# Router rows in an encoder kernel: the second copy is copied from the first, and a group's eight scatters are issued together

## The chip, the cores and the metric

The kernel runs on one core of a Trainium2 chip. The core has five engines that run their own instruction streams and meet at semaphores: TensorE (PE), VectorE (DVE), ScalarE (ACT), GpSimd (POOL) and SyncE (SP, which issues most transfers here). The time is device microseconds (us) of one execution; a kernel's figure is the median of its runs.

## The reference, cut to what matters

Four blocks follow one another over 64 sequences of 128 tokens of width 128, each with a layer norm in front and a residual behind it. The change lies where the first block's output is prepared for the second, a mixture of experts with two experts per token:

```python
x = x + L0_xattn(layernorm(x), fside, ctx, ctx)      # 16 heads, keys from fside (128) and ctx (120)
x = x + L0_ffn(layernorm(x))                         # below
x = x + L1_xattn(layernorm(x), ctx, ctx)             # 16 heads, 120 keys
x = x + L1_ffn(layernorm(x))                         # small adapters, two of eight per token

def L0_ffn(h):                                       # h: 8192 tokens x 128
    q, k, v = split(h @ wqkv.T, 3)                   # 8 numbers each
    logits = einsum('ej,j->e', softmax(q[:, None] * k[None, :]), v)
    top, idx = top_k(logits, 2); scores = softmax(top)
    # a token's output: the sum over its two experts of
    # score * ((silu(a) * g) @ w2[e].T),  a, g = split(h @ w1[e].T)
```

## The kernel before, in words

The 64 sequences are worked on in 16 groups (`NG`) of 4 sequences. The first attention layer is a pipeline over steps g = -4 to 17, written out in full; in step g each engine runs its own fixed list of pieces for groups g+3 (input), g+2 (keys and queries), g+1 (row maxima), g (attention), g-1 and g-2 (router). A step has eight units u; PE, ACT and DVE walk through the units and their places, and POOL and SP have a list per step. What orders the work is these lists alone: an engine that waits for a semaphore holds all that stands behind it in its list.

The router of a group normalises the group's 4 x 128 output rows (`normalise`, L1053), multiplies them by `wqkv` on PE, and forms on DVE, spread over the next step's units, the two experts, their scores and a destination row for each (`form_slots`, ready at place (5, 1), L1145). A token's normalised row is then sent twice to a table in HBM, once for each of its two experts: `scatter` (L1227) issues four indirect DMAs for one copy k, each with 128 rows of 132 numbers. The 132 are the row, its score and its token's number; as score and number differ between the two copies, `xn` holds two full copies, `xn[p][:, k]`, in two buffers p by the group's parity. Before the change both copies are computed by the same four `tensor_scalar` instructions each.

When all 16 groups are through, the scatters' landing ends the layer, and a second phase runs 135 tiles of 128 table rows through the experts. The second attention layer and the adapters follow; the change does not touch them.

The lines on which the prediction rests are POOL's list in step g, from L464 to L492: scatter of copy 0 of group g-3, the bias on x (L473), the deviation (L1223, L1225) and the normalisation of copy 0 of group g-1, scatter of copy 1 of group g-3, the normalisation of x of group g+3 (L486), the normalisation of copy 1 of group g-1. In front of them stand the splits of keys (L412 to L418) and queries and the copy of the context (L457), which is used below to mark where a step begins on POOL.

Of the kernel before, what the change touches and what calls it, by code (L numbers as in the profile page):

```python
# [7 lines left out]
I32 = mybir.dt.int32  # L8
# [76 lines left out]
def attention_layer(nc, x_in, x_out, side_t_in, ctx_in, ctx_t_in, layer, consts, route, stacks, ys=None, expert_w=None,  # L85
# [85 lines left out]
    with ExitStack() as c:  # L171
# [234 lines left out]
        def _(pool):  # L406
# [30 lines left out]
            def step(g):  # L437
# [3 lines left out]
                if first:  # L441
# [18 lines left out]
                    if later:  # L460
                        emptied(pool, g2, "QP")
                        wait_apart(pool, k_split, g2.n + (1 if KP_FIRST else 0), passed)
                        split([qf[:]], q_parts, q_split, (g2.n - 1) * 4 + (2 if KP_FIRST else 0))
                    late = g.n < NG  # L464
                    if g.n <= NG and (g + -3).exists:
                        rt.scatter(pool, g + -3, 0)
                    if g.n == NG:
                        rt.scatter(pool, g + -3, 1)
                    if g.exists:
# [5 lines left out]
                    if (g + -1).exists:  # L475
                        rt.deviation(pool, g + -1)
                    if (g + -1).exists and late:
                        rt.normalise(pool, nc.gpsimd, g + -1, 0)
                    if late and (g + -3).exists:
                        rt.scatter(pool, g + -3, 1)  # L480
                    if g3.exists:
                        pool.wait_ge(rstd_ready, g3.n + 1)
                        wait(pool, misc_filled, job_done(g2, "XT"))
                    if g3.exists and g3.n > 0:
# [3 lines left out]
                        last.then_inc(normed, 1)  # L488
                    if (g + -2).exists and g.n >= NG:
                        for k in range(TOP):  # L490
                            rt.scatter(pool, g + -2, k)
                    if (g + -1).exists and late:  # L492
                        rt.normalise(pool, nc.gpsimd, g + -1, 1)
                else:
# [26 lines left out]
            if first:  # L521
                for p in range(2):
                    nc.gpsimd.memset(rt.xn[p][:, :, :, D:ROW], 0.0)
                fill_rest(0)
                pool.wait_ge(route.consts_loaded, 48)
# [92 lines left out]
        def _(dve):  # L618
# [141 lines left out]
            def step(g):  # L760
# [8 lines left out]
                for u in range(UPS):  # L769
# [17 lines left out]
                    if first and (g.n, u) == (NG, 4):  # L787
                        for k in range(TOP):
                            rt.normalise(dve, nc.vector, g + -1, k)
                if first and g.n == -2:  # L790
# [185 lines left out]
REGION = TOKENS + S  # L976
ROW = D + 4
TILES = TOKENS * TOP // S + E - 1
TILE_COLUMNS = (TILES + S - 1) // S
# [17 lines left out]
class Router:  # L997
# [5 lines left out]
    def __init__(self, nc, c, route, sem, out_t, passed, emptied):  # L1003
# [4 lines left out]
        self.stats, self.mv, self.rstd = sb("stats", [S, GB, 6]), sb("mv", [S, GB, 2]), sb("rstd", [S, GB])  # L1008
        self.xn = two(lambda p: sb(f"xn{p}", [S, TOP, GB, ROW]))
        self.xnT, self.qkv = sb("xnT", [D, GB * S]), sb("qkv", [S, GB, 3 * E])  # L1010
# [14 lines left out]
             "e2_ready", "hits_ready", "slot_ready", "order", "copied"))  # L1025
        self.scattered = two(lambda p: two(lambda k: sem(f"R_scattered{p}{k}")))

# [11 lines left out]
    def statistics(self, dve, g, part):  # L1039
# [3 lines left out]
        if part < 2:  # L1043
            for b in range(2 * part, 2 * part + 2):
                self.nc.vector.bn_stats(self.stats[:, b], self.out_t[g.par][:, b]).then_inc(self.stats_ready, 1)
        else:
            wait_apart(dve, self.stats_ready, (g.n + 1) * GB, self.passed)
            wait(dve, self.copied, g.n)
            for b in range(GB):
                last = self.nc.vector.bn_aggr(self.mv[:, b], self.stats[:, b])  # L1050
            last.then_inc(self.aggregated, 1)

    def normalise(self, eng, vec, g, k):  # L1053
        eng.wait_ge(self.rstd_ready, g.n + 1)

        wait(eng, self.scattered[g.par][k], g.pair * GB * 16)
        for b in range(GB):
            last = vec.tensor_scalar(self.xn[g.par][:, k, b, 0:D], self.out_t[g.par][:, b], self.mv[:, b, 0:1],  # L1058
                                     self.rstd[:, b:b + 1], ALU.subtract, ALU.mult)
        last.then_inc(self.copied if k else self.normed, 1)  # L1060

# [60 lines left out]
    def form_slots(self, dve, g, part):  # L1122
# [16 lines left out]
        else:  # L1139
            self.after(dve, g, "slots")  # L1140
            v.tensor_copy(self.xn[g.par][:, 0, :, D], self.g0[:])
            v.tensor_tensor(self.xn[g.par][:, 1, :, D], self.e2[:], self.g0[:], ALU.mult)
            v.tensor_scalar(self.xn[g.par][:, :, :, D + 1].bitcast(I32), self.route.row_i[:], float(g.n * TOP * GB * S),
                            None, ALU.add)
# [49 lines left out]
    def fill(self, pe, g, name, misc):  # L1194
        mm = self.nc.tensor.matmul
        if name == "RX":
            pe.wait_ge(self.normed, g.n + 1)
            for b in range(GB):
                last = self.nc.tensor.transpose(misc[:, b * S:(b + 1) * S], self.xn[g.par][:, 0, b, 0:D], self.route.ident[:])
        elif name == "RQ":  # L1200
# [19 lines left out]
    def deviation(self, pool, g):  # L1220
        wait(pool, self.copied, g.n)
        wait_apart(pool, self.aggregated, g.n + 1, self.passed)
# [4 lines left out]
    def scatter(self, pool, g, k):  # L1227
        pool.wait_ge(self.slot_ready, g.n + 1)
        pool.wait_ge(self.copied, g.n + 1)
        for b in range(GB):  # L1230
            self.nc.gpsimd.indirect_dma_start(  # L1231
                out=self.route.xs, out_offset=bass.IndirectOffsetOnAxis(ap=self.slot[g.par][:, b, k:k + 1], axis=0),
                in_=self.xn[g.par][:, k, b], in_offset=None).then_inc(self.scattered[g.par][k], 16)

    def scattering_done(self, pool):
        for p in range(2):
            for k in range(TOP):
                pool.wait_ge(self.scattered[p][k], NG // 2 * GB * 16)

# [545 lines left out]
```

## Time and profile before

| what | us |
|---|---|
| median of 3 runs (1623.03 to 1643.1) | 1626.54 |
| the profiled execution, its own time | 1615.89 |
| its span, first to last instruction | 1614.2 |
| PE busy | 1385.0 |
| DVE busy | 1088.4 |
| ACT busy | 874.5 |
| POOL busy | 868.6 |

The span is 1.7 us shorter than the profiled execution's own time, which lies 10.65 us under the median. PE is busy for 86% of the span, so a place where all engines stand still is worth looking for; the first attention layer ends at about 733 us, the experts' phase at about 1045 us. Sums over the whole span mix four phases; the rows further down are of the first layer, step by step. An engine's busy time counts a matrix multiplication that runs at half clock as long as it takes, so a slow stretch shows as busy.

### The profile page before, as it was taken

What the parts mean: (1) busy time and instruction counts of PE and PEld (TensorE: products, weight loads), DVE (VectorE), ACT (ScalarE), POOL (GpSimd) and SP (SyncE); (2) the same over time, 40 slices, a digit from 0 to 9 for tenths busy, and PEclk for the clock granted to TensorE, in tenths of its full rate; (3) what the DMA queues carried; (4) which work ended last, traced back from release to release, by engine and by line L of the source; (5) the groups of instructions that cost most, each with busy time, mean ns of one, the idle gap of its engine ahead of it and who ended that gap; (6) DMA issues with size and microseconds to landing.
All of it is one profiled execution on the core that took longest, in us unless ns stands there. A gap on an engine that the chain in (4) does not pass through costs nothing. (4 is left out here: it accounts for less than half of the span.)

```text
span 1614.2 us, 46512 instructions
## 1 busy us (share of the span) xinstructions
PE 1385.0 (86%) x16805; PEld 1123.3 (70%) x16805; DVE 1088.4 (67%) x3395; ACT 874.5 (54%) x1634; POOL 868.6 (54%) x1021
## 2 busy tenths in 40 slices
PE   1799889898899888836999999738999999979998
PEld 0478666676676666625999999715777777757776
DVE  6778777777777776442655544447888888757776
ACT  1367656656566564614666655414666666634444
POOL 4457677777777774544666666534445444112221
PEclk9899999998999898857999999957999999979999
DMA  6677666665665552042222222178989987412221
GB/s 182 190 226 217 206 182 182 182 182 174 175 193 175 175 164 67 26 157 58 61 63 65 63 63 58 49 188 235 251 253 264 261 255 228 143 47 66 78 73 52
DMA packets 183990, 239.30 MB, mean 148 GB/s; under 512 B 37744, under 2 KB 147184, under 8 KB 176608
## 3 DMA queue, kind: packets, MB, share of 16 engines
q1 hardware_dynamic: 164608, 209.51, 43.1%
q0 software_dynamic: 13024, 25.91, 6.5%
q8 instruction: 131, 2.15, 0.6%
q10 hardware_dynamic: 6144, 1.06, 0.4%
q14 instruction: 83, 0.68, 0.1%
HBM read 148.34 MB, written 87.00 MB: 146 GB/s over the span
## 5 line engine op out<-in xcount | busy, mean ns | idle before, releaser
L708 DVE TENSOR_REDUCE L_neg_max<-L_ps_mx 128x2 f32<-128x496 f32 (+1 forms) x768 | 495.6, 661 | 178.8 <-PE L_ps_mx L865 136.3
L587 ACT ACTIVATE L_p<-L_ps_sc 120x512 f32<-120x512 f32 (+1 forms) x768 | 421.1, 599 | 285.3 <-PE L_ps_sc L852 258.4
L865 PE MATMUL L_ps_mx<-stack_k,stack_q 118*128 118x248 bf16 (+1 forms) x2048 | 307.6, 254 | 54.9 <-DMA stack_q<-L_q_rows 24.4
L852 PE MATMUL L_ps_sc<-stack_q,stack_k 122*120 122x128 bf16 (+1 forms) x3072 | 312.1, 226 | 23.2 <-DMA stack_q<-L_mT 12.1
L852 PEld LDWEIGHTS L_ps_sc<-stack_q,stack_k 122*120 122x120 bf16 (+1 forms) x3072 | 248.0, 126 | 90.0 <-issue 43.8
L885 PE MATMUL L_ps_o<-L_p,L_v 120*9 120x128 f32 (+1 forms) x6144 | 243.3, 282 | 23.0 <-issue 19.7
L865 PEld LDWEIGHTS L_ps_mx<-stack_k,stack_q 118*128 118x128 bf16 x2048 | 151.5, 102 | 107.8 <-DVE L_neg_max L708 47.3
L885 PEld LDWEIGHTS L_ps_o<-L_p,L_v 120*9 120x9 f32 (+1 forms) x6144 | 149.7, 92 | 77.3 <-issue 55.0
L1440 DVE TENSOR_TENSOR M_hT<-M_act_a,M_ps_g 128x384 f32<-128x384 f32 x135 | 74.9, 555 | 127.4 <-issue 90.9
L1231 POOL DMA_INDIRECT routed_in<-R_xn,R_slot x128 | 127.0, 992 | 39.9 <-issue 31.8
L1363 POOL DMA_INDIRECT routed_out<-M_y,M_x x135 | 132.0, 978 | 27.8 <-issue 24.0
L1409 ACT COPY M_w<-stack_k 128x768 f32 x135 | 112.1, 832 | 54.2 <-PE M_ps_g L1386 28.0
L1386 PE MATMUL M_ps_a<-M_xT,M_w 128*128 128x128 f32 x810 | 113.5, 277 | 0.0
L1386 PE MATMUL M_ps_g<-M_xT,M_w 128*128 128x128 f32 x810 | 113.2, 276 | 0.0
L1359 POOL COPY M_w<-stack_q 128x384 f32 x135 | 67.9, 503 | 83.6 <-PE M_ps_y L1395 71.6
L1395 PE MATMUL M_ps_y<-M_w,M_hT 128*128 128x128 f32 x810 | 112.6, 275 | 0.0
L1414 ACT ACTIVATE M_act_a<-M_ps_a 128x384 f32<-128x384 f32 x135 | 66.2, 490 | 85.3 <-PE M_ps_a L1386 76.8
L412 POOL TENSOR_TENSOR L_rem<-L_kf,L_k_parts_sb 128x512 f32<-128x512 f32 (+1 forms) x30 | 36.8, 1227 | 138.7 <-ACT L_k_parts_sb L552 138.1
L412 POOL TENSOR_TENSOR L_rem<-L_qf,L_q_parts_sb 128x512 f32<-128x512 f32 x30 | 34.8, 1160 | 137.0 <-ACT L_q_parts_sb L547 137.0
L1058 POOL TENSOR_SCALAR R_xn<-L_out,R_mv,R_rstd 128x128 f32<-128x128 f32 x120 | 94.3, 793 | 17.5 <-DMA routed_in<-R_xn,R_slot 16.9
L1386 PEld LDWEIGHTS M_ps_g<-M_xT,M_w 128*128 128x128 f32 x810 | 101.9, 193 | 0.0
L1386 PEld LDWEIGHTS M_ps_a<-M_xT,M_w 128*128 128x128 f32 x810 | 101.9, 193 | 0.0
(193 smaller groups left out, 2393.9 us busy)
## 6 DMA issues: line engine op xcount, KB each, us to landing
L_q_rows<-L_q_parts_sb SPq DMA_DIRECT2D x192, 192.0 KB, 4.0
stack_q<-L_q_rows SPq DMA_DIRECT2D x192, 192.0 KB
stack_k<-L_k_rows SPq DMA_DIRECT2D x96, 372.0 KB
stack_k<-L_k_rows SPq DMA_DIRECT2D x96, 180.0 KB
L_k_rows<-L_k_parts_sb SPq DMA_DIRECT2D x32, 372.0 KB
M_x<-routed_in SPq DMA_DIRECT2D x135, 66.0 KB
x<-L_out SPq DMA_DIRECT2D x32, 256.0 KB
L_x<-routed_out POOLq DMA_DIRECT2D x32, 256.0 KB
```

The costliest lines, as they stand in the source:

```text
L587: nc.scalar.activation(p_t[t][u % 2][:, quarter * 4 * S:(quarter + 1) * 4 * S], ps_sc[n % NSC][0:KEYS[t], :], ACT.Exp).then_inc(sc_read, 1)
L708: nc.vector.tensor_reduce(neg_max[:, b, kk * HPB:(kk + 1) * HPB], v, AX.X, ALU.max, negate=True).then_inc(max_read, 1)
L852: last = mm(ps_sc[n % NSC][0:KEYS[t], j * S:(j + 1) * S], k_st[p][:, b // 2, h, b % 2, k0:k0 + KEYS[t]], q_st[p][:, b // 2, h, b % 2], sta ...
L865: last = mm(ps_mx[i % NMX][:, j * NK:(j + 1) * NK], q_st[p][0:TERM_TOP, b // 2, h, b % 2], k_st[p][0:TERM_TOP, b // 2, h, b % 2], start=Tr ...
L885: last = mm(ps_o[r:r + DH + 1, col:col + S], v_t[t][p][:, b, h, :], p_t[t][u % 2][:, j * S:(j + 1) * S], start=(t == 0), stop=(t == NT - 1))
L1058: last = vec.tensor_scalar(self.xn[g.par][:, k, b, 0:D], self.out_t[g.par][:, b], self.mv[:, b, 0:1], self.rstd[:, b:b + 1], ALU.subtract, ...
L1231: self.nc.gpsimd.indirect_dma_start(out=self.route.xs, out_offset=bass.IndirectOffsetOnAxis(ap=self.slot[g.par][:, b, k:k + 1], axis=0), i ...
L1363: nc.gpsimd.indirect_dma_start(out=ys, out_offset=bass.IndirectOffsetOnAxis(ap=token_row, axis=0), in_=y_t[ts % NY][:], in_offset=None).th ...
L1386: last = nc.tensor.matmul(out[:, k * S:(k + 1) * S], w1[th % NW][:, half + k * 128:half + (k + 1) * 128], xT[p][:], start=True, stop=True)
L1395: last = nc.tensor.matmul(ps_y[p][:, 0:D], hT[p][:, k * S:(k + 1) * S], w2[ty % NW][:, k * D:(k + 1) * D], start=(k == 0), stop=(k == FC - 1))
L1409: nc.scalar.copy(w1[tw % NW][:], w1_all[:, bass.ds(e_w * W1, W1)]).then_inc(w1_ready, 1)
L1440: nc.vector.tensor_tensor(hT[p][:], act_a[p][:], ps_g[p][:, 0:FC * S], ALU.mult).then_inc(hT_ready, 1)
```

## The change: what it does

Three things change on POOL, in the first layer alone. Copy 1 of a group's rows is no longer computed from the layer's output but copied from copy 0 by one instruction (`copy_rows`). The two scatters of a group stand together, as eight DMAs, at the end of the step's list. And they belong to group g-2, so that a group is sent in the step in which its destinations are formed, where before it was sent one step later (the last two groups were sent as now). Waits that guarded the statistics' buffers ask for copy 0 alone (`normed`), and the DVE piece that writes scores and token numbers into the rows waits for `copied`.

```diff
@@ POOL, step g, first layer
-                    late = g.n < NG
-                    if g.n <= NG and (g + -3).exists:
-                        rt.scatter(pool, g + -3, 0)
-                    if g.n == NG:
-                        rt.scatter(pool, g + -3, 1)
                     if g.exists:
 
                         pool.wait_ge(normed, g.n + 1)
@@
                     if (g + -1).exists:
                         rt.deviation(pool, g + -1)
-                    if (g + -1).exists and late:
-                        rt.normalise(pool, nc.gpsimd, g + -1, 0)
-                    if late and (g + -3).exists:
-                        rt.scatter(pool, g + -3, 1)
+                    if (g + -1).exists and g.n < NG:
+                        rt.normalise(pool, nc.gpsimd, g + -1)
+                        rt.copy_rows(pool, nc.gpsimd, g + -1)
                     if g3.exists:
                         pool.wait_ge(rstd_ready, g3.n + 1)
                         wait(pool, misc_filled, job_done(g2, "XT"))
@@
                         last.then_inc(normed, 1)
-                    if (g + -2).exists and g.n >= NG:
+                    if (g + -2).exists:
                         for k in range(TOP):
                             rt.scatter(pool, g + -2, k)
-                    if (g + -1).exists and late:
-                        rt.normalise(pool, nc.gpsimd, g + -1, 1)
@@ DVE, step NG, unit 4
-                        for k in range(TOP):
-                            rt.normalise(dve, nc.vector, g + -1, k)
+                        rt.normalise(dve, nc.vector, g + -1)
+                        rt.copy_rows(dve, nc.vector, g + -1)
@@ Router.statistics
             wait_apart(dve, self.stats_ready, (g.n + 1) * GB, self.passed)
-            wait(dve, self.copied, g.n)
+            wait(dve, self.normed, g.n)
@@ Router
-    def normalise(self, eng, vec, g, k):
+    def normalise(self, eng, vec, g):
         eng.wait_ge(self.rstd_ready, g.n + 1)
 
-        wait(eng, self.scattered[g.par][k], g.pair * GB * 16)
+        wait(eng, self.scattered[g.n % XN_RING][0], g.n // XN_RING * GB * 16)
+        rows = self.xn[g.n % XN_RING]
         for b in range(GB):
-            last = vec.tensor_scalar(self.xn[g.par][:, k, b, 0:D], self.out_t[g.par][:, b], self.mv[:, b, 0:1],
+            last = vec.tensor_scalar(rows[:, 0, b, 0:D], self.out_t[g.par][:, b], self.mv[:, b, 0:1],
                                      self.rstd[:, b:b + 1], ALU.subtract, ALU.mult)
-        last.then_inc(self.copied if k else self.normed, 1)
+        last.then_inc(self.normed, 1)
+
+    def copy_rows(self, eng, vec, g):
+        rows = self.xn[g.n % XN_RING]
+        eng.wait_ge(self.normed, g.n + 1)
+        wait(eng, self.scattered[g.n % XN_RING][1], g.n // XN_RING * GB * 16)
+        vec.tensor_copy(rows[:, 1, :, 0:D], rows[:, 0, :, 0:D]).then_inc(self.copied, 1)
@@ Router.form_slots, last part
             self.after(dve, g, "slots")
+            dve.wait_ge(self.copied, g.n + 1)
@@ Router.deviation
-        wait(pool, self.copied, g.n)
+        wait(pool, self.normed, g.n)
```

`XN_RING` is 2, so `g.n % XN_RING` is the parity as before.

On POOL a step of the middle of the first layer reads before, from the last split of the queries to the first split of the next group's keys (`R_xn` the router's rows, `L_xn` the input's, `L_x` the residual with its bias, `routed_in` the table in HBM):

```order
L418 TENSOR_TENSOR L_q_parts_sb<-L_rem,L_q_parts_sb 128x512
L1231 DMA routed_in<-R_xn,R_slot 67584x132 x4
L473 TENSOR_TENSOR L_x<-L_x,C_bias_bc 128x512
L1223 TENSOR_SCALAR R_rstd<-R_mv 128x4
L1225 TENSOR_TENSOR R_rstd<-R_rstd,C_half_neg 128x4
L1058 TENSOR_SCALAR R_xn<-L_out,R_mv,R_rstd 128x128 x4
L1231 DMA routed_in<-R_xn,R_slot 67584x132 x4
L486 TENSOR_SCALAR L_xn<-L_x,L_mv,L_rstd 128x128 x4
L1058 TENSOR_SCALAR R_xn<-L_out,R_mv,R_rstd 128x128 x4
L412 TENSOR_TENSOR L_rem<-L_kf,L_k_parts_sb 128x4x128
```

and with the change:

```order
L418 TENSOR_TENSOR L_q_parts_sb<-L_rem,L_q_parts_sb 128x512
L468 TENSOR_TENSOR L_x<-L_x,C_bias_bc 128x512
L1224 TENSOR_SCALAR R_rstd<-R_mv 128x4
L1226 TENSOR_TENSOR R_rstd<-R_rstd,C_half_neg 128x4
L1052 TENSOR_SCALAR R_xn<-L_out,R_mv,R_rstd 128x128 x4
L1060 COPY R_xn<-R_xn 128x4x128
L480 TENSOR_SCALAR L_xn<-L_x,L_mv,L_rstd 128x128 x4
L1232 DMA routed_in<-R_xn,R_slot 67584x132 x8
L412 TENSOR_TENSOR L_rem<-L_kf,L_k_parts_sb 128x4x128
```

The two rows of four DMAs became one of eight behind `L_xn`, and the second normalisation one copy. At the layer's end, from step 15's normalisation of copy 0 on, POOL reads before

```order
L1058 TENSOR_SCALAR R_xn<-L_out,R_mv,R_rstd 128x128 x4
L1231 DMA routed_in<-R_xn,R_slot 67584x132 x4
L1058 TENSOR_SCALAR R_xn<-L_out,R_mv,R_rstd 128x128 x4
L1231 DMA routed_in<-R_xn,R_slot 67584x132 x8
L1223 TENSOR_SCALAR R_rstd<-R_mv 128x4
L1225 TENSOR_TENSOR R_rstd<-R_rstd,C_half_neg 128x4
L1231 DMA routed_in<-R_xn,R_slot 67584x132 x16
```

and with the change

```order
L1052 TENSOR_SCALAR R_xn<-L_out,R_mv,R_rstd 128x128 x4
L1060 COPY R_xn<-R_xn 128x4x128
L1232 DMA routed_in<-R_xn,R_slot 67584x132 x8
L1224 TENSOR_SCALAR R_rstd<-R_mv 128x4
L1226 TENSOR_TENSOR R_rstd<-R_rstd,C_half_neg 128x4
L1232 DMA routed_in<-R_xn,R_slot 67584x132 x16
```

The eight DMAs ahead of the last deviation are those of group 13 in both; before, they are issued in step 16, and with the change in step 15.

## Rows read from the trace of the kernel before

**Rows 1.** The page: the span and the busy time of each engine.

```profile
span 1614.2 us, 46512 instructions
PE 1385.0 (86%) x16805; PEld 1123.3 (70%) x16805; DVE 1088.4 (67%) x3395; ACT 874.5 (54%) x1634; POOL 868.6 (54%) x1021
```

**Rows 2.** Windows: stretch, its length, busy us (x instructions), granted clock, DMA share, GB/s.

```profile
core 0: us, PE busy (x) PEld busy (x) DVE busy (x) ACT busy (x) POOL busy (x), PEclk, DMA share, GB/s
145.01:178.51 33.50, 32.24 (x522) 26.00 (x521) 30.15 (x97) 24.34 (x51) 21.87 (x26) 1.00 0.70 203
178.51:584.27 405.76, 364.31 (x5197) 280.08 (x5195) 302.69 (x943) 244.61 (x499) 298.85 (x330) 0.93 0.61 180
```

**Rows 3.** Timeline of POOL over one step: start, us, instruction, [idle before <-releaser].

```profile
253.63 1.17 POOL L412 TENSOR_TENSOR L_rem<-L_kf,L_k_parts_sb 128x512 f32<-128x512 f32 x1 [6.72 <-ACT L_k_parts_sb L552]
...
260.38 0.60 POOL L457 COPY L_v<-L_ctx 120x512 f32<-120x512 f32 x1
...
264.72 1.10 POOL L1231 DMA_INDIRECT routed_in<-R_xn,R_slot  x1 [0.16 <-issue]
...
268.67 0.96 POOL L1231 DMA_INDIRECT routed_in<-R_xn,R_slot  x1 [0.30 <-issue]
...
276.23 1.09 POOL L1231 DMA_INDIRECT routed_in<-R_xn,R_slot  x1 [0.17 <-issue]
...
280.17 0.96 POOL L1231 DMA_INDIRECT routed_in<-R_xn,R_slot  x1 [0.30 <-issue]
281.18 3.14 POOL L486 TENSOR_SCALAR L_xn<-L_x,L_mv,L_rstd 128x128 f32<-128x128 f32 x4
284.31 3.27 POOL L1058 TENSOR_SCALAR R_xn<-L_out,R_mv,R_rstd 128x128 f32<-128x128 f32 x4
```

**Rows 4.** Windows of 3.6 us, without scatters and in two scatter stretches; then behind one.

```profile
149.40:153.00 3.60, 3.60 (x66) 3.09 (x62) 3.53 (x15) 1.64 (x5) 2.95 (x4) 1.00 1.11 343
267.30:270.90 3.60, 1.90 (x16) 0.49 (x14) 1.45 (x5) 0.69 (x2) 3.16 (x4) 0.96 1.11 344
278.80:282.40 3.60, 2.02 (x38) 1.20 (x27) 1.35 (x2) 1.38 (x3) 3.13 (x4) 1.00 0.63 208
270.00:275.00 5.00, 4.56 (x36) 3.29 (x39) 3.12 (x9) 2.99 (x6) 4.26 (x6) 0.66 0.89 259
```

**Rows 5.** Timeline of PE in the step that has no scatters.

```profile
165.30 0.40 PE L852 MATMUL L_ps_sc<-stack_q,stack_k 122*128 122x128 bf16 x4 [0.40 <-DMA stack_q<-L_mT]
...
166.40 0.39 PE L865 MATMUL L_ps_mx<-stack_k,stack_q 118*128 118x248 bf16 x2 [0.70 <-DMA stack_q<-L_q_rows]
```

**Rows 6.** Timelines in step 16: eight scatters in a row, PE and ACT beside them.

```profile
686.53 1.06 POOL L1231 DMA_INDIRECT routed_in<-R_xn,R_slot  x1 [0.17 <-issue]
...
695.49 0.95 POOL L1231 DMA_INDIRECT routed_in<-R_xn,R_slot  x1 [0.30 <-issue]
...
689.98 1.04 PE L885 MATMUL L_ps_o<-L_p,L_v 128*9 128x128 f32 x16 [0.68 <-ACT L_p L587]
...
698.04 0.58 ACT L614 COPY L_o_sb<-L_ps_o 128x512 f32<-128x512 f32 x1 [7.81 <-remote]
```

**Rows 7.** Timelines in step 16: the next eight scatters, PE and ACT beside them.

```profile
711.11 1.08 POOL L1231 DMA_INDIRECT routed_in<-R_xn,R_slot  x1 [3.02 <-DVE R_slot L1145]
...
719.21 0.25 PE L1212 MATMUL L_misc<-R_hits,C_ones 128*128 128x8 bf16 x4
...
720.17 0.96 POOL L1231 DMA_INDIRECT routed_in<-R_xn,R_slot  x1 [0.31 <-issue]
...
721.13 0.19 ACT L1183 COPY R_ranks<-L_misc 128x40 f32<-128x40 f32 x1 [5.91 <-remote]
```

**Rows 8.** Timelines of POOL and DVE in the step without scatters.

```profile
149.16 1.27 POOL L473 TENSOR_TENSOR L_x<-L_x,C_bias_bc 128x512 f32<-128x512 f32 x1
...
155.47 3.12 POOL L486 TENSOR_SCALAR L_xn<-L_x,L_mv,L_rstd 128x128 f32<-128x128 f32 x4
...
156.35 0.35 DVE L1145 CAST R_slot<-R_slot_f 128x8 uint32<-128x8 f32 x1
```

More of the change, by code:

```diff
@@ L521, in _ @@
             if first:
-                for p in range(2):
-                    nc.gpsimd.memset(rt.xn[p][:, :, :, D:ROW], 0.0)
+                for rows in rt.xn:
+                    nc.gpsimd.memset(rows[:, :, :, D:ROW], 0.0)
                 fill_rest(0)
@@ L977 @@
 ROW = D + 4
+XN_RING = 2
 TILES = TOKENS * TOP // S + E - 1
@@ L1008, in __init__ @@
         self.stats, self.mv, self.rstd = sb("stats", [S, GB, 6]), sb("mv", [S, GB, 2]), sb("rstd", [S, GB])
-        self.xn = two(lambda p: sb(f"xn{p}", [S, TOP, GB, ROW]))
+        self.xn = [sb(f"xn{i}", [S, TOP, GB, ROW]) for i in range(XN_RING)]
         self.xnT, self.qkv = sb("xnT", [D, GB * S]), sb("qkv", [S, GB, 3 * E])
@@ L1025, in __init__ @@
              "e2_ready", "hits_ready", "slot_ready", "order", "copied"))
-        self.scattered = two(lambda p: two(lambda k: sem(f"R_scattered{p}{k}")))
+        self.scattered = [two(lambda k: sem(f"R_scattered{i}{k}")) for i in range(XN_RING)]
     CHAIN = ("products", "max", "weighted", "reciprocals", "logits", "top", "top_index", "index", "picked",
@@ L1140, in form_slots @@
             self.after(dve, g, "slots")
-            v.tensor_copy(self.xn[g.par][:, 0, :, D], self.g0[:])
-            v.tensor_tensor(self.xn[g.par][:, 1, :, D], self.e2[:], self.g0[:], ALU.mult)
-            v.tensor_scalar(self.xn[g.par][:, :, :, D + 1].bitcast(I32), self.route.row_i[:], float(g.n * TOP * GB * S),
+            dve.wait_ge(self.copied, g.n + 1)
+            v.tensor_copy(self.xn[g.n % XN_RING][:, 0, :, D], self.g0[:])
+            v.tensor_tensor(self.xn[g.n % XN_RING][:, 1, :, D], self.e2[:], self.g0[:], ALU.mult)
+            v.tensor_scalar(self.xn[g.n % XN_RING][:, :, :, D + 1].bitcast(I32), self.route.row_i[:], float(g.n * TOP * GB * S),
                             None, ALU.add)
@@ L1198, in fill @@
             for b in range(GB):
-                last = self.nc.tensor.transpose(misc[:, b * S:(b + 1) * S], self.xn[g.par][:, 0, b, 0:D], self.route.ident[:])
+                last = self.nc.tensor.transpose(misc[:, b * S:(b + 1) * S], self.xn[g.n % XN_RING][:, 0, b, 0:D], self.route.ident[:])
         elif name == "RQ":
@@ L1232, in scatter @@
                 out=self.route.xs, out_offset=bass.IndirectOffsetOnAxis(ap=self.slot[g.par][:, b, k:k + 1], axis=0),
-                in_=self.xn[g.par][:, k, b], in_offset=None).then_inc(self.scattered[g.par][k], 16)
+                in_=self.xn[g.n % XN_RING][:, k, b], in_offset=None).then_inc(self.scattered[g.n % XN_RING][k], 16)
     def scattering_done(self, pool):
-        for p in range(2):
+        for i in range(XN_RING):
             for k in range(TOP):
-                pool.wait_ge(self.scattered[p][k], NG // 2 * GB * 16)
+                pool.wait_ge(self.scattered[i][k], len(range(i, NG, XN_RING)) * GB * 16)
 ROUTE_STAGES = {
```

## The prediction

> **What bounds the kernel now.** I read the page first: PE is busy for 86% of the span, POOL for 54% [rows 1]. The change touches POOL in the first layer alone, so I then cut that layer at POOL's copy of the context (L457), which stands once in every step, and asked for the windows. The step from 145.01 us (g = 2) is the last one without scatters and has all other work of the router: 33.50 us, PE busy for 32.24, clock 1.00. The ten steps behind it (g = 3 to 12) take 405.76 us, 40.58 each, at a clock of 0.93, with as many matrix multiplications (5197, against 522 in one step) [rows 2]. So a step with scatters costs 7.08 us more. POOL is not what grew too long: in front of the keys' split it stands idle for 6.72 us, waiting for ACT [rows 3].
>
> The timeline of POOL shows where a step's scatters lie: four are issued from 264.72 to 269.63 us, four from 276.23 to 281.13, 4.9 us each [rows 3]. The windows beside them show what the other engines do then. Without scatters PE issues 66 multiplications in 3.6 us while the transfer engines are full (DMA share 1.11). In the first four's later part it issues 16 in the same length and at the same DMA share, with DVE busy for 1.45 us of 3.60 and ACT for 0.69; in the second four's it issues 38 at a share of 0.63 [rows 4]. The transfers' load alone is therefore not it: the loss stands where scatters are issued. Behind the first four the mean clock of 5.0 us is 0.66, which is a spell at 1.2 GHz, after PE had been nearly idle [rows 4].
>
> I split the 7.08 us. The step without scatters holds 0.40 + 0.70 = 1.10 us in which PE waits for transfers into its stacks [rows 5]; a longer step hides these, so the step's own work is 32.4 us and the loss 8.18. The spell at half clock costs 0.34 x 5.0 = 1.7 of it. The rest, 6.48 us, are the two stalls, 3.24 us each, so a row of four loses its 4.9 us of issue less 1.66.
>
> **The change part by part.**
>
> *The copy.* Removed are four normalisations on POOL, 3.27 us, and added is one copy of 128x512 numbers. Its nearest row is the copy of 120x512 in 0.60 us [rows 3]; an addition of this size, which reads two inputs, bounds it from above with 1.27 [rows 8]. POOL gains 2.0 to 2.7 us per step, I take 2.7. All of it lies beside POOL's 6.72 us of idle time: 0 on the path, and nothing less, as the keys' split waits for ACT. On DVE, in step 16, four of eight normalisations become one copy, under 1 us either way, once: 0.
>
> *Scatters at the list's end.* Counted on the step without scatters: x's normalisation ends at 158.59, the copy ahead of it pushes that to 159.2, and the destinations are ready at 156.70 [rows 8]. So the eight go out at once, without a wait, from 159.2 to about 169.1, as eight took from 686.53 to 696.44, 9.91 us [rows 6]. Behind them on POOL stands only the keys' split of the next step. Before, POOL's last piece ended at 287.58, 27.2 us after the copy of the context at 260.38 [rows 3]; now it ends 169.1 - 145.0 = 24.1 us after it. No one waits longer for POOL. The first four leave the stretch in which SP's queue is full; that is worth nothing to PE by itself, since it runs undisturbed through such a stretch when there are no scatters [rows 4].
>
> *What eight in a row cost.* This decides. In step 16 eight stand in a row today: PE ends its multiplications at 691.02, ACT, which takes their result, starts at 698.04, behind 7.81 us of idle time, 1.6 us after the last scatter was issued [rows 6]. That is 7.0 us lost, though the experts' weights are loaded in the same stretch. By the rule of the fours, issue less 1.66, it would be 9.91 - 1.66 = 8.2. The second eight there lose less: the result of 719.46 is taken at 721.13, 1.7 us late, but few results pass between engines in that stretch [rows 7]. Bounds: 3.2 (a row of eight stalls as long as one of four) and 8.2; I take 7.5, between the two nearest values, 7.0 and 8.2. The clock falls once, as now: 1.7, at least 0 and at most twice that, 3.4.
>
> *Sum.* A full step becomes 32.4 + 7.5 + 1.7 = 41.6 us, 1.0 more than 40.58. Scatters of this kind stand in 13 steps (g = 3 to 15); I take the last three, which have less other work, like the rest: 13 x 1.0 = +13. As groups are sent one step earlier, g = 2 gets eight as well: 41.6 - 33.5 = +8. And the eight at 686.53 in step 16 belong to group 13, which now goes in step 15: the 7.0 us in which ACT stood still there are gone, and PE and DVE go on only after ACT, so -7. Together +14: 1615.89 + 14 = 1630. The profiled execution lies 10.65 us under the median of the runs shown, so on their scale 1641.
>
> A rule that speaks against all this stands in the Trainium skill, page "SBUF — State Buffer", section "SBUF: two separate sides": a DMA cannot be slowed by a compute instruction, and vice versa; only the port that VectorE and GpSimd share can make them wait. By it neither the scatters' place nor their grouping would reach PE or ACT, and the time would be that of the first rival. The trace differs: 16 multiplications where 66 run otherwise.
>
> **The rivals.**
>
> *Grouping is free.* Each scatter costs its share, 6.48 us per eight, however they are grouped. For it: the fours lose with full and with half-full queues. Against it: the free 1.66 us, which a row of eight has once and two rows of four have twice. The full step stays at 40.6, g = 2 gets +7, step 16 gives 7 back: 1616, or 1627 on the runs' scale. The same comes out if the stalls' cause is not the scatters' issue at all.
>
> *A row stalls once (faster).* If a row has one stall of 3.2 us whatever its length, the step is 32.4 + 3.2 + 1.7 = 37.3: 13 x -3.3 = -43, g = 2 +4, step 16 -7: -46, 1570, or 1580 on the runs' scale, -2.9%. For it: the second eight in step 16, with 1.7 us. Against it: the 7.0 us of the first.
>
> *One long stall costs the clock more (slower).* Place: from unit 6 into the next step's first units, where PE would now be held for 8.2 us in one piece instead of twice 3.2. If the spell at half clock behind it grows with the stall and costs 3.4 us, the step is 32.4 + 8.2 + 3.4 = 44.0: 13 x 3.4 = +44, g = 2 +10.5, step 16 -7: +48, 1664, or 1675, +3.0%. It passes 2% from a step of 42.9 us on (14 x 2.3 = 32). For it: PE is the bound of these steps, and nothing hides a stall. Against it: 3.4 us is in no row; the spell that rows show cost 1.7.
>
> **How the numbers follow.** My forecast, 7.0 to 8.2 us per eight with the clock as now, has 41% and lies from 1634 to 1651; grouping is free 25%, 1618 to 1634; the clock 20%, 1652 to 1690; a row stalls once 12%, 1572 to 1604; that POOL's list slips and the keys come late 2%, over 1675. A measurement of this kernel tells about 2%, 32 us, from no change: faster 0.12, same 0.66, slower 0.22. The range from 1600 to 1674 leaves out nearly all of the faster rival and the upper half of the slower one, some 20%. The predicted time is that of the likeliest case, 1641.
>
> **What the changed profile would show.** Windows cut at the copy of the context: steps of g = 3 to 12 at about 41.6 us, and g = 2 no longer 33.5 but as long as they. POOL's timeline: one copy of about 0.6 us, eight scatters right behind the normalisation of x, and still over 5 us of idle time in front of the keys' split. A window over the step's first half, where the first four stood, with the clock at 1.00 and some 18 multiplications per us; one over the later 7 us of the eight scatters with a third of that or less. In step 16 ACT no longer stands still for 7.81 us. The size is wrong if the ten full steps take under 39 us or over 43 each; the reason is wrong if PE stalls outside the scatters' stretch, or if POOL no longer waits in front of the keys' split.

## The result, and the profile after

The changed kernel takes 1641.09 us (median of 34 runs, 1625.91 to 1649.15), the kernel before 1627.39 in the same number of runs (1608.41 to 1643.1): a ratio of 1.0095 (95% interval 1.0073 to 1.0116; so with all ratios below), slower by a little under one per cent. Its profiled execution took 1640.92 us; the page begins so (the answer to [rows 1]):

```profile
span 1639.2 us, 46480 instructions
PE 1395.2 (85%) x16805; PEld 1123.6 (69%) x16805; DVE 1088.1 (66%) x3392; ACT 876.1 (53%) x1634; POOL 830.4 (51%) x976
```

POOL has 38 us less to do, and the span is 25 us longer. The windows of the changed kernel, cut at the copy of the context as in [rows 2] (length, busy us and instructions by engine, granted clock, DMA share, GB/s), are those of step g = 2 and of the ten steps g = 3 to 12:

```profile
147.82:188.91 41.09, 36.35 (x523) 27.60 (x522) 30.12 (x97) 24.34 (x51) 27.49 (x32) 0.92 0.60 179
188.91:602.14 413.23, 367.37 (x5197) 278.16 (x5195) 301.55 (x943) 246.40 (x499) 271.93 (x299) 0.90 0.60 177
```

Step g = 2 has become as long as the others, 41.09 us against 33.50. The ten full steps take 41.32 each against 40.58, at a clock of 0.90 against 0.93. In between, POOL's timeline of one step (start, length, instruction, idle time before it) answers to [rows 3]:

```profile
230.73 0.60 POOL L457 COPY L_v<-L_ctx 120x512 f32<-120x512 f32 x1
...
241.25 0.61 POOL L1060 COPY R_xn<-R_xn 128x512 f32<-128x512 f32 x1
241.85 3.16 POOL L480 TENSOR_SCALAR L_xn<-L_x,L_mv,L_rstd 128x128 f32<-128x128 f32 x4
245.18 1.11 POOL L1232 DMA_INDIRECT routed_in<-R_xn,R_slot  x1 [0.18 <-issue]
...
254.21 0.96 POOL L1232 DMA_INDIRECT routed_in<-R_xn,R_slot  x1 [0.30 <-issue]
265.38 1.16 POOL L412 TENSOR_TENSOR L_rem<-L_kf,L_k_parts_sb 128x512 f32<-128x512 f32 x1 [10.21 <-ACT L_k_parts_sb L544]
```

The copy takes 0.61 us, the eight scatters stand right behind x's normalisation and end 24.4 us after the copy of the context, and POOL then waits 10.21 us for ACT, longer than the 6.72 of before. Windows of the same step show where the time lies (the answer to [rows 4]):

```profile
230.73:245.18 14.45, 14.29 (x251) 12.02 (x253) 13.94 (x44) 9.83 (x22) 12.94 (x17) 1.00 0.84 254
247.60:254.60 7.00, 4.11 (x36) 1.87 (x36) 2.45 (x4) 2.12 (x5) 5.20 (x6) 0.71 0.57 178
250.70:253.20 2.50, 1.78 (x21) 0.66 (x20) 0.42 (x1) 0.84 (x2) 1.89 (x3) 0.50 0.43 147
256.70:260.70 4.00, 4.00 (x29) 3.00 (x29) 3.63 (x10) 2.44 (x5) 0.00 (x0) 0.50 0.23 48
260.70:263.20 2.50, 2.50 (x47) 1.96 (x47) 2.05 (x5) 1.66 (x5) 0.00 (x0) 0.98 0.70 229
```

Up to the first scatter PE issues 251 multiplications in 14.45 us, 17.4 per us, at full clock. In 7.0 us beside the scatters it issues 36, 5.1 per us, while DVE is busy for 2.45 us of 7.00 and ACT for 2.12. The granted clock falls to 0.50, its level of 1.2 GHz, inside the stall, and PE, fully busy again from 256.7 on, works 4.0 us more at that level. PE's timeline in the stall shows what a held engine looks like; the last line is the same work once the stall is over:

```profile
252.36 1.10 PE L877 MATMUL L_ps_o<-L_p,L_v 128*9 128x128 f32 x4 [0.57 <-issue]
253.80 1.09 PE L877 MATMUL L_ps_o<-L_p,L_v 128*9 128x128 f32 x4 [0.34 <-issue]
255.24 1.11 PE L877 MATMUL L_ps_o<-L_p,L_v 120*9 120x128 f32 x3 [0.35 <-issue]
...
260.74 1.07 PE L877 MATMUL L_ps_o<-L_p,L_v 128*9 128x128 f32 x32
```

It issues four multiplications in 1.1 us, then stops for 0.34 us with no releaser that the profile could name (`issue`: the engine waited for nothing that the profile shows), and so on; behind the stall 32 of them go through in 1.07 us. The three engines go on together: PE starts at 252.36, 253.80, 255.24 and 256.69 us, ACT at 252.40 and 255.27, DVE at 253.82 and 256.72, so in steps of 1.44 us. Code loading is not what holds them in this step: from 247 to 257 us no queue of instruction fetches moved a packet.

At the layer's end the last scatter of all is issued at 742.36 us, where before it was 731.91 (POOL's timelines, the changed kernel first, then the one before):

```profile
742.36 0.96 POOL L1232 DMA_INDIRECT routed_in<-R_xn,R_slot  x1 [0.30 <-issue]
```

```profile
731.91 0.96 POOL L1231 DMA_INDIRECT routed_in<-R_xn,R_slot  x1 [0.31 <-issue]
```

So the layer accounts for 10.5 us of the 25 by which the two profiles differ. Most of the rest, 13.0 us, lies in the experts' phase, in which nothing was changed: 297.2 us from its first tile's multiplication to the last's before, 310.2 after. Whether that belongs to the change is taken up below by profiling both kernels once more.

### The profile page after: what moved, and what is told of

It reads as the page before. It is cut to its first block and busy times, and to the rows that moved or that the text cites. A ratio compares the mean times of both kernels' runs of the same rounds, so it can differ in the third digit from the quotient of the medians.

```text
span 1639.2 us, 46480 instructions
## 1 busy us (share of the span) xinstructions
PE 1395.2 (85%) x16805; PEld 1123.6 (69%) x16805; DVE 1088.1 (66%) x3392; ACT 876.1 (53%) x1634; POOL 830.4 (51%) x976
## 5 line engine op out<-in xcount | busy, mean ns | idle before, releaser
L857 PE MATMUL L_ps_mx<-stack_k,stack_q 118*128 118x248 bf16 (+1 forms) x2048 | 311.5, 257 | 52.5 <-DMA stack_q<-L_q_rows 24.6
L877 PE MATMUL L_ps_o<-L_p,L_v 120*9 120x128 f32 (+1 forms) x6144 | 251.2, 283 | 28.6 <-issue 24.3
L1396 PEld LDWEIGHTS M_ps_y<-M_w,M_hT 128*128 128x128 f32 x810 | 101.3, 192 | 0.2 <-DVE M_hT L1441 0.2
```

The source lines that it names most:

```text
L857: last = mm(ps_mx[i % NMX][:, j * NK:(j + 1) * NK], q_st[p][0:TERM_TOP, b // 2, h, b % 2], k_st[p][0:TERM_TOP, b // 2, h, b % 2], start=Tr ...
L877: last = mm(ps_o[r:r + DH + 1, col:col + S], v_t[t][p][:, b, h, :], p_t[t][u % 2][:, j * S:(j + 1) * S], start=(t == 0), stop=(t == NT - 1))
L1396: last = nc.tensor.matmul(ps_y[p][:, 0:D], hT[p][:, k * S:(k + 1) * S], w2[ty % NW][:, k * D:(k + 1) * D], start=(k == 0), stop=(k == FC - 1))
```

## The experiments

The theory to be tested is the prediction's: scatters issued in a row hold the other engines, for about their issue less 1.66 us, so eight in a row cost a little more than twice four. Its rivals: the copy is what costs; the lag or the place in the step is what costs; each scatter costs the same however they are grouped.

**The copy alone, the scatters alone.** First run: the copy, with the scatters as before, four in front of the bias and four in front of x's normalisation.

```diff
+                    if g.n <= NG and (g + -3).exists:
+                        rt.scatter(pool, g + -3, 0)
...
+                    if late and (g + -3).exists:
+                        rt.scatter(pool, g + -3, 1)
...
+                        rt.copy_rows(pool, nc.gpsimd, g + -1)
```

> The copy in place of the second normalisation, with the scatters in the order and the groups of the kernel before (two rows of four per step, a group three steps behind). Theory (POOL has idle time in front of the keys' split, the copy is free): 1627 us as the kernel before, ratio 0.997 to 1.003, ten full steps (g = 3 to 12) 40.6 us each. Rival (the copy itself, or the wait of the scores for it, is what the change costs): 1641, ratio 1.009, steps of 41.3.

Measured: 1624.89 us, ratio 1.001 (0.9967 to 1.0052). The window of its ten full steps:

```profile
181.00:586.29 405.29, 362.73 (x5197) 277.92 (x5195) 303.20 (x943) 244.15 (x499) 273.62 (x300) 0.94 0.60 181
```

40.53 us a step: POOL has 25 us less to do in this stretch (273.62 against 298.85) and nobody is faster for it. Second run: the scatters as changed, with copy 1 normalised as before.

```diff
-        vec.tensor_copy(rows[:, 1, :, 0:D], rows[:, 0, :, 0:D]).then_inc(self.copied, 1)
+        for b in range(GB):
+            last = vec.tensor_scalar(rows[:, 1, b, 0:D], self.out_t[g.par][:, b], ...)
+        last.then_inc(self.copied, 1)
```

> The scatters as in the changed kernel (eight in a row at the list's end, two steps behind), but copy 1 is normalised by four instructions of its own as before. Theory (the row of eight is what costs): 1641 as the changed kernel, ratio 1.007 to 1.012, full steps 41.3 us. Rival (the copy is what costs): 1627.

Measured: 1642.9 us, ratio 1.0127 (1.0056 to 1.0197), 41.96 us a full step. The slowdown comes with the scatters and without the copy. (The step is 0.4 to 0.6 us longer than the changed kernel's in its two profiles; why is open.)

**Shorter rows.** In the next two a step's eight scatters are spread over POOL's list: copy 1 of group g-3 ahead of and inside the router's normalisation, copy 0 of group g-2 inside and behind x's normalisation.

```diff
+EARLY = {'q': 1, 'bias': 1, 'dev': 1, ('n', 1): 1}
+LATE = {('x', 0): 1, ('x', 1): 1, ('x', 3): 1, 'end': 1}
```

```diff
+EARLY = {'q': 2, ('n', 1): 2}
+LATE = {('x', 0): 2, 'end': 2}
```

The names are the pieces behind which so many scatters are issued: the queries' split, the bias, the deviation, an instruction of the router's normalisation (n) or of x's (x), the copy at the end.

> Changed kernel, but the eight scatters of a step are issued one at a time, with 0.6 to 1.6 us of POOL's other work between two of them (copy 1 of group g-3 ahead of and in the router's normalisation, copy 0 of group g-2 in the normalisation of x and behind it). Theory of the prediction (a row of scatters stalls the others for its issue less a free 1.66 us): a single scatter takes 0.98 us and stalls nothing, the full step falls to 33 to 35 us, 13 steps gain 6 to 8 each: 1530 to 1560, ratio 0.94 to 0.96. Rival, grouping is free (each scatter costs 0.81 us wherever it stands): step 40.6, 1625, ratio 1.00. Rival, each row of scatters has a stall of its own of 3 us: steps over 50 us.

> As singles, but in four rows of two scatters, 2.4 to 4 us of POOL's other work between them. Theory (issue less 1.66 us): a row of two issues for 2.25 us and loses 0.6, four of them 2.4 and the clock as before 1.7 or less: step 35 to 36.5, 13 steps gain 4 to 5.5: 1560 to 1580, ratio 0.96 to 0.97. Rival, grouping is free: 1625, ratio 1.00.

Measured: singles 1566.49 us, ratio 0.9662 (0.9594 to 0.973); pairs 1580.78, ratio 0.9736 (0.9672 to 0.9801). The windows of their ten full steps, singles first:

```profile
181.43:534.86 353.43, 322.56 (x5197) 260.92 (x5195) 308.85 (x943) 242.70 (x499) 278.47 (x299) 1.00 0.68 207
```

```profile
178.53:554.03 375.50, 329.20 (x5197) 263.43 (x5195) 304.07 (x943) 244.43 (x499) 275.92 (x300) 1.00 0.65 195
```

35.34 and 37.55 us a step, both at full clock. That a scatter has one price however they are grouped is out. Both steps are longer than expected, though. Counted from the prediction's 32.4 us a row of two costs (37.55 - 32.4) / 4 = 1.3 us, where the rule gave 0.6, and single scatters still cost something; but no run comes down to 32.4, and from the shortest step below, 34.06, it is 0.9. Part of what singles have left over is another wait, which the timeline of PE names:

```profile
267.69 0.63 PE L1225 MATMUL L_misc<-C_ident,R_xn 128*128 128x128 f32 x4 [1.25 <-POOL R_xn L1075]
```

Four scatters ahead of and inside the router's normalisation make its rows late, and PE waits 1.25 us for them.

**Place and lag held fixed.** The next kernel is the changed one with one edit: the same eight scatters of the same group, two of them behind each of the four instructions of x's normalisation. The second is singles with only two scatters, in place of four, ahead of the end of the router's normalisation.

```diff
                         for b in range(GB):
                             last = nc.gpsimd.tensor_scalar(xn[:, b], ...)
+                            if (g + -2).exists:
+                                rt.scatter(pool, g + -2, b // 2, (b % 2 * 2, b % 2 * 2 + 1))
```

```diff
+EARLY = {'bias': 1, 'dev': 1, ('n', 3): 1, ('x', 0): 1}
+LATE = {('x', 1): 1, ('x', 2): 1, ('x', 3): 1, 'end': 1}
```

> Changed kernel with one edit: the same eight scatters of the same group (two steps behind), issued as four rows of two inside the normalisation of x, one of its four instructions (0.79 us) ahead of each row. Theory (it is the length of the row): four rows of two lose 1.0 to 1.3 us each as in pairs, the full step is 36.4 to 37.6 us in place of 41.3, 1570 to 1585, ratio to the kernel before 0.967 to 0.977. Rival (the lag of two steps or the place at the list's end is what costs): 1641, steps of 41.

> As singles, but only two single scatters stand ahead of the router's normalisation in place of four; in singles PE stands idle for 1.25 us in a step, waiting for POOL's normalised rows. Theory (a single scatter costs 0.3 us or less, that wait is what is left): step 34.2 us in place of 35.5, 13 x -1.25 = -16: 1550, ratio 0.956. Rival (another wait takes its place): 1566, ratio 0.966.

Measured: split4 1587.85 us, ratio 0.9781 (0.9705 to 0.9856); late 1555.93, ratio 0.9567 (0.9489 to 0.9645). The windows of the ten full steps, split4 first:

```profile
183.15:549.64 366.49, 340.87 (x5197) 269.44 (x5195) 298.85 (x943) 242.52 (x499) 275.83 (x300) 0.97 0.67 200
```

```profile
180.23:524.23 344.00, 327.31 (x5198) 260.07 (x5197) 305.63 (x944) 240.15 (x500) 281.18 (x299) 1.00 0.71 213
```

36.65 and 34.40 us. Lag, group and number of scatters of split4 are the changed kernel's, and 4.7 us a step are gone: neither the lag nor the end of the list is what costs. Its time came out 3 us above what was expected. In late the wait for the normalised rows is gone and the step is 0.94 us shorter, of 1.25 that the wait had; in its place PE waits 6.0 us in the ten steps for transfers into `stack_q`, for which it did not wait in singles. The whole came out 6 us above the 1550 expected.

**Bytes, and place.** One execution each. The first writes 4 numbers per row in place of 132, into a table of 4 columns; the experts take the other 128 from a fixed place, so that only the first layer can be compared. The second issues the eight behind the queries' split.

```diff
-                out=self.route.xs, ...  in_=self.xn[g.n % XN_RING][:, k, b], ...
+                out=self.route.xs, ...  in_=self.xn[g.n % XN_RING][:, k, b, D:ROW], ...
```

```diff
+                    if g.n <= NG and (g + -3).exists:
+                        for k in range(TOP):
+                            rt.scatter(pool, g + -3, k)
                     if g.exists:
                         ...                                 # the bias on x
```

> Changed kernel, but a scatter writes only the last 4 of a row's 132 numbers, into a table of 4 columns, so the number of DMAs and of rows stays and the bytes fall to 3%. The experts' phase takes the other 128 numbers from a fixed place, so only the first layer is compared. Theory (the issue of row after row is what stalls the others, not the bytes): steps of g = 3 to 12 still 40 to 42 us. Rival (the bytes that the scatters write are what holds the others): steps of 33 to 36 us.

> Changed kernel, but the row of eight stands right behind the queries' split, where the first row of four stood before and the transfer queues are full, for a group three steps behind. Theory (the length of the row decides, not the place): full steps 40 to 43 us, as the changed kernel's 41.3, with the stall from 2.3 us behind the first scatter to 1.5 us behind the last. Rival (the full queues make the stall longer): steps over 44 us. Rival (at this place other work covers the stall): under 39.

The windows of the ten full steps, thin first:

```profile
186.17:600.22 414.05, 368.34 (x5197) 281.83 (x5195) 301.68 (x943) 246.20 (x499) 272.15 (x300) 0.88 0.56 164
```

```profile
183.64:608.89 425.25, 366.95 (x5197) 279.80 (x5195) 301.82 (x943) 244.26 (x499) 271.40 (x300) 0.89 0.57 172
```

41.40 us with 3% of the bytes: what holds the engines is not the amount of data. The number of scatters, of their rows and of their packets (256 a step) is the same in both kernels, so which of these it goes with is not shown. 42.52 us in the stretch where SP's queue is full: the place adds about 1 us to 9, no more (early took 1658.03 us).

**Is it the row, or the time?** All of this could mean that a scatter must follow another directly, or that it follows too soon. One tiny POOL instruction ahead of each of the changed kernel's eight scatters tells these apart.

```diff
         for b in range(GB):
+            self.nc.gpsimd.tensor_scalar(self.pause[:, i], self.route.half_neg[:], EPS, None, ALU.add)
             self.nc.gpsimd.indirect_dma_start(...)
```

> Changed kernel, with one tiny POOL instruction (4 numbers per partition, 0.24 us in the profile) ahead of each of the eight scatters at the list's end, so that a scatter is issued every 1.5 to 1.7 us in place of every 1.27. Theory (what counts is the time between two scatters; at 1.9 us and more, as in late, nothing is lost): between the two, steps of 36 to 40 us, 1570 to 1620. Rival (any instruction between two scatters ends the row): steps of 34.5, 1555. Rival (a row of eight is one row as long as POOL does no work of some length): 41.3, 1641.

Measured: 1623.23 us, ratio 0.9971 (0.9949 to 0.9994). POOL's timeline, PE's beside its end, and the window of the ten full steps:

```profile
275.38 1.11 POOL L1236 DMA_INDIRECT routed_in<-R_xn,R_slot  x1 [0.17 <-issue]
276.53 0.25 POOL L1235 TENSOR_SCALAR R_pause<-C_half_neg 128x4 f32<-128x4 f32 x1
276.96 1.03 POOL L1236 DMA_INDIRECT routed_in<-R_xn,R_slot  x1 [0.18 <-issue]
...
285.84 1.03 POOL L1236 DMA_INDIRECT routed_in<-R_xn,R_slot  x1 [0.17 <-issue]
```

```profile
282.82 0.28 PE L844 MATMUL L_ps_sc<-stack_q,stack_k 122*128 122x128 bf16 x2 [0.26 <-issue]
286.72 0.57 PE L857 MATMUL L_ps_mx<-stack_k,stack_q 118*128 118x248 bf16 x2 [3.62 <-DVE L_neg_max L700]
```

```profile
180.08:587.25 407.17, 352.72 (x5197) 273.98 (x5195) 300.97 (x943) 243.43 (x499) 295.08 (x380) 0.92 0.61 180
```

No scatter follows another directly any more, one starts every 1.48 us in place of 1.27, and the step is 40.72 us, 0.6 to 0.9 less than with the plain row. The rival that any instruction ends the row is out, and so is the middle course that I expected (36 to 40 us): at 1.48 us nearly all of the step's loss is still there, at the 1.87 us and more of singles and late nearly none of it is left. (Outside the ten steps the pauses gave more: step g = 2 takes 37.37 us in place of 41.09, and by the two ratios the whole run is 1.2% under the changed kernel's.) The stall has another shape, though. With stops of over 0.7 us counted, in which none of PE, DVE and ACT starts anything, the changed kernel's first stop comes 2.2 to 3.1 us behind the first scatter's start, and others follow. Here the engines run on for longer, and in nine of ten steps there is one stop of 2.9 to 3.7 us, from 6.1 to 8.3 us behind the first start on; in the step shown that is from 282.9 us to 285.85.

**Time alone.** The last kernel issues the changed kernel's eight scatters one by one: four behind the instructions of x's normalisation, four behind three tiny instructions (PAUSES) each. Where there is no x to normalise, at the layer's end, all eight stand behind such pauses.

```diff
+                            if (g + -2).exists:
+                                rt.scatter(pool, g + -2, 0, [b])
...
+                        for b in range(GB):
+                            rt.scatter(pool, g + -2, 1, [b], PAUSES)
```

> Changed kernel with the same eight scatters of the same group two steps behind, one at a time: four behind the four instructions of x's normalisation (0.79 us each), four behind three tiny POOL instructions each, so that about 2.1 us lie between the starts of two scatters, as in late, but without other scatters ahead of the router's normalisation. Theory (the time between two scatters decides, whatever POOL does in it): steps of 34 to 34.8 us as in late, and the end of the layer 7 us shorter than there, as no group waits for step 16: 1540 to 1556, ratio 0.948 to 0.957. Rival (tiny instructions do not end a row, as in pause8 at 1.5 us): the last four act as a row, 3 us more per step, steps of 37 to 38, 1590, ratio 0.98. Rival (POOL's list now ends too late for the keys' split): no idle time in front of it, steps over 36.

Measured: 1547.67 us, ratio 0.9503 (0.9441 to 0.9565), faster than both kernels, and the lowest time here (its interval overlaps that of late). POOL's timeline, the window of the ten full steps, and that of a row of eight at the layer's end, issued from 568.14 to 582.50 us with pauses alone:

```profile
228.44 1.12 POOL L1247 DMA_INDIRECT routed_in<-R_xn,R_slot  x1 [0.17 <-issue]
229.62 0.79 POOL L480 TENSOR_SCALAR L_xn<-L_x,L_mv,L_rstd 128x128 f32<-128x128 f32 x1
230.60 1.04 POOL L1247 DMA_INDIRECT routed_in<-R_xn,R_slot  x1 [0.18 <-issue]
...
238.71 1.05 POOL L1247 DMA_INDIRECT routed_in<-R_xn,R_slot  x1 [0.16 <-POOL R_pause L1244]
239.80 0.56 POOL L1244 TENSOR_SCALAR R_pause<-C_half_neg 128x1 f32<-128x1 f32 x3
240.52 1.05 POOL L1247 DMA_INDIRECT routed_in<-R_xn,R_slot  x1 [0.17 <-POOL R_pause L1244]
...
243.63 1.17 POOL L412 TENSOR_TENSOR L_rem<-L_kf,L_k_parts_sb 128x512 f32<-128x512 f32 x1
```

```profile
180.97:521.58 340.61, 324.11 (x5197) 260.03 (x5195) 302.02 (x943) 240.49 (x499) 306.13 (x420) 1.00 0.72 215
568.14:582.50 14.36, 13.07 (x235) 10.89 (x233) 9.74 (x27) 10.73 (x23) 12.96 (x29) 1.00 0.12 38
```

34.06 us a step, at full clock, with starts as close as 1.81 us (238.71 to 240.52) and only tiny instructions between. Beside the eight at the layer's end PE issues 235 multiplications in 14.36 us, 16.4 per us, where the changed kernel's row of eight left it 5.1 (the transfer engines have little else to do there, share 0.12; in the ten steps it is 0.72). The keys' split now follows the last scatter without idle time, so POOL's list has no room left in this step. The list of what PE waits for (us in total, times, longest) in the ten full steps shows the change of kind, the changed kernel first, spread behind it:

```profile
PE L_ps_o L877 <- issue: 23.6, 45, 1.0
PE L_ps_mx L857 <- DVE L_neg_max L700: 10.8, 10, 1.2
PE L_misc L822 <- issue: 7.5, 10, 1.3
```

```profile
PE L_misc L832 <- DVE L_att L657: 5.5, 9, 0.8
...
PE L_misc L828 <- issue: 2.2, 10, 0.3
PE L_ps_mx L863 <- issue: 1.9, 4, 0.5
```

The 45 stops ahead of L_ps_o, in which PE waited for nothing that the profile shows, are gone. Of the kind there were 56 with 31.8 us in all (0.7 us in one that is not shown); 14 short ones are left, 4.1 us in ten steps.

**What the untouched stretches do by themselves.** Both kernels as they are, one execution each.

> The kernel before, profiled once more, for the spread of the stretches that no edit touches. If the experts' phase (297 us between its first and last tile in the first profile, 310 in the changed kernel's) only spreads from run to run, it comes out anywhere from 297 to 310; if the change slows it, at 297. Full steps 40.6 us.

> The changed kernel, profiled once more, for the same reason: the experts' phase anywhere from 297 to 310 us if it only spreads, 310 if the change slows it. Full steps 41.3 us, the start-up steps (g = -1 to 1) 95 to 100 us together.

The windows of the ten full steps, the kernel before first:

```profile
180.59:582.01 401.42, 358.64 (x5197) 276.72 (x5195) 300.30 (x943) 244.01 (x499) 298.46 (x330) 0.94 0.61 182
```

```profile
188.15:604.00 415.85, 368.48 (x5196) 283.42 (x5195) 301.00 (x943) 245.99 (x499) 271.86 (x299) 0.88 0.59 176
```

40.14 and 41.59 us a step. The experts' phase took 306.2 us in the kernel before and 302.5 in the changed one, the other way round than in the first pair: it spreads by 8 to 9 us between two executions of one kernel, so the 13 us there can't be laid to the change. The last scatter was issued at 728.3 and 745.0 us, 16.7 apart, after 10.5 in the first pair. The mean of the two, 13.6 us, is close to what the medians differ by, 13.7, which leaves next to nothing for the phases behind.

## Why the prediction came out as it did, point by point

*What bounds the kernel.* The reading of [rows 2 to 4], that scatters hold all engines and that nothing else makes a step 7 us longer, held: with the same instructions on PE, and 8 scatters a step, the step falls to 34.06 us when they are 1.8 us apart. The Trainium skill's rule that was weighed against it, page "SBUF — State Buffer", section "SBUF: two separate sides", would have let neither place nor grouping reach PE; how far apart the same scatters are issued moves the step from 34.06 to 41.6 us here. Thin adds that it is not the amount of data: with 3% of it the effect is undiminished.

*The copy.* 0.61 us where 0.60 was taken, 0 on the path: copy_only's 1.001.

*Scatters at the list's end.* From 245.18 to 255.17, without a wait, ending 24.4 us after the copy of the context (24.1 worked out); POOL's idle time grew to 10.21 us. Nobody waits longer for POOL.

*What eight in a row cost.* Taken were 7.5 for the stall and 1.7 for the clock, a step of 41.6 us. Measured 41.32 and 41.59. The clock's term was read as a spell behind the stall; in the step shown it begins inside it, and what PE loses at 1.2 GHz when it works again is half of 4.0 us, 2.0 in place of 1.7. The base of both terms, 32.4 us, is in no run: spread, in which nothing stalls for long, takes 34.06, with PE busy for 32.41 of them. From there a row of eight costs 7.3 to 7.5 us with the clock, not 9.2, and two rows of four 6.1 to 6.5: part of what the prediction laid to the scatters is other waiting of a full step. In the difference of the full steps, which was forecast, the base cancels. The half-clock spell is longer than before, yet the third rival (3.4 us and a step of 44.0) did not come, since in the step shown the rest of the spell lies where PE is held anyway.

*The sum.* By terms, as first and second pair of profiles: step g = 2 +7.6 and +8.2 (predicted +8); the ten full steps +7.5 and +14.4 (+10); from step 13 to the last scatter -7.4 and -5.3 (predicted +3 - 7 = -4). This last is the term that was mis-sized: the last three steps were given +1.0 each like the full ones, though they have less other work; step 13 shows +0.1 and +1.1. Of step 16 the prediction held: where ACT's 7.81 us stood [rows 6] its longest wait is now 4.18 us, for a result of PE (the kernel before has the same wait, 4.17), until the last group's row of eight (6.85 us, 5.91 before [rows 7]); the row of group 13, now in step 15, has one of 5.34 us. The start-up steps up to g = 2, put at nothing, came out at +2.8 and -0.6; the first of these makes up for most of the tail's miss in the first pair. Together +10.5 and +16.7, in the mean 13.6, against +14. That the mean agrees so closely is in part luck: errors that cancel.

*Where the reason was too narrow.* The prediction counted rows: a row loses its issue less a free 1.66 us. As a fit to rows of four and eight that was enough for this change. Rows of two do not decide on it: counted from 32.4 us they cost 1.1 (split4) to 1.3 us (pairs), from 34.06 0.6 to 0.9, where the rule gives 0.6. It fails for the kernel with a tiny instruction between scatters, which has rows of one, for which the rule gives nothing, and still takes 6.7 us more than spread. What decides is the time between two starts: in long series 1.27 and 1.48 us stall, 1.81 us and more do not; where between 1.48 and 1.81 it turns, no run shows. That the stall comes later at 1.48 us than at 1.27 looks like something that fills up when scatters come faster than it empties; this is a guess from the spacings, and no run tests it. So a rival that I did not name was there: the same eight scatters at a little distance cost almost nothing, and the two kernels were paying 6.1 to 7.5 us a step that neither had to pay.

*The rivals that were named.* Grouping is free: between two rows of four and one of eight it nearly is (40.1 to 40.6 against 41.3 to 41.6), as a rule it is far off. A row stalls once: no, eight in a row lost 8.9 to 9.2 us counted from 32.4 (7.3 to 7.5 from 34.06), more than twice what a row of four did (3.9 to 4.1, or 3.0 to 3.3). One long stall costs the clock more: the spell did grow, its price hardly.

## What to carry to other kernels

Where indirect DMAs are issued back to back from GpSimd, cut windows over their stretch and count what the other engines issue there; if it falls to a third with no releaser named, put other work of the same engine between them (here a distance of 1.8 us from start to start was enough), before thinking of their order, their bytes or their lag. An engine off the critical path can be the right place for such pauses even when they are empty. And take a "price per row" from a layout that varies the thing in question: fours and eights alone could not tell a row's length from the distance of its members.

## What the runs showed of the hardware

- Scatters of 128 rows issued eight in a row every 1.27 us hold PE, DVE and ACT from 2.2 to 3.1 us after the first one's start to at most 1.7 us after the last one's recorded end (changed kernel, two profiles); at 1.48 us the three stop for 2.9 to 3.7 us, from 6.1 to 8.3 us after the first start on. In spread, at 1.81 us or more, there is no time over 0.45 us in the scatters' stretch in which none of the three starts anything, and PE's longest stop without a releaser is 0.5 us. In the experts' phase one is issued every 2.12 us (median), and most tiles take PE no longer than that.
- The stall does not depend on the bytes (41.40 us a step with 16 bytes a row, 41.3 to 41.6 with 528) and hardly on how full SP's queue is (42.52).
- That the stall outlives the last record fits the Trainium skill, page "Perfetto Trace Analysis", section "DMA Instruction — SWDGE (GPSIMD)": the profile ends such an instruction when its descriptors are written, and the transfer goes on behind that. The trace agrees: in the step shown the last record ends at 255.17 us, the scatters' last packet at 256.09, and PE runs on from 256.69. No run here shows which part of the chip the engines are held by; that stays open.
- The experts' phase, the same code on the same data, took 297.2 to 310.2 us in four executions of the two kernels; in each of them some single tiles take 3 us and more in place of 2.12. A comparison of two single profiles has to be cut at the stretch that was changed.
